# A two-layer transformer-like block in float32: state space and second cross attention put into one phase

## The diff under test

The two phases become one. The four chunks are written out ahead of the first pair of the cross attention, in another order: recurrence of chunk i, residual and statistics of chunk i - 1, the taps of chunk i + 1, the combination of chunk i, the two normalisations of chunk i - 1. The inner normalisation no longer measures the normalised tokens. With v the variance of r, the variance of the normalised tokens is v / (v + eps), so r is brought to the inner norm by one factor, (v (1 + eps) + eps^2) ** -0.5; both roots are taken from the one set of statistics and both normalisations read r. The first tap is made by ScalarE, which also makes 1 - decay as a sigmoid of the negated argument. The split of x into halves is made chunk by chunk; the first context is split by ScalarE and VectorE between the chunks. The queries of the first pair are made behind the last chunk's state output, ahead of its output product. The two last chunks' transposes and feature stores and the last one's normalisation stand between the first units of the first pair. Loads of the first context are issued by the same phase, and the loads for its second sequence and the DMA transposes are issued in the same stream as before, the latter only once all chunks' tokens are stored and turned. The loop over pairs keeps its instructions.

The diff, cut to its core (declarations of tiles and semaphores, the old phase and the bodies of some functions whose operations are those of the old phase are left out):

```diff
--- before.py
+++ after.py
...
-def state_space_phase(k):
...
-def cross_attention_phase(k):
+def state_cross_phase(k):
...
-    FIRST_BANKS = (6, 3, 4, 7)
+    FIRST_BANKS = (0, 1, 2, 3)
...
+    DECAY, XS, SEL, U, G = range(5)
+    DECAYED, KEPT, DRIVEN, SELECTED, U_DONE, G_DONE = range(6)
+    NA = 6
+    chunk_of = lambda v, i, n: v[:, i * n:(i + 1) * n, :]
...
+        PROJECTIONS = ((DECAY, k.wd1, N1), (XS, k.wsin1, N1), (SEL, k.wsel1, N1), (U, k.wi1, 128), (G, k.wg1, 128))
+        ACTIVATIONS = ((DECAY, decay, ACT.Sigmoid, k.bd1, 1.0), (DECAY, keep, ACT.Sigmoid, negated_bd, -1.0),
+                       (XS, xs, ACT.Tanh, k.bsin1, 1.0), (SEL, sel, ACT.Sigmoid, k.bsel1, 1.0),
+                       (U, u, ACT.Tanh, k.bi1, 1.0), (G, g, ACT.Sigmoid, k.bg1, 1.0))
+        split = lambda v: v.rearrange("p (b s) -> p b s", b=CB)
+        act_count = lambda i, x: i * NA + x + 1
...
-        def run(engine, step, prologue, epilogue):
+        def run(engine, step, prologue, epilogue, between=lambda s: None):
             prologue()
             for s in range(NU):
                 step(0, s, first=True)
+                between(s)
...
+            sp.dma_start(ctxT[:, :].unsqueeze(1), k.dram["ctxT"][0:1, :, :].rearrange("b d c -> d b c"))\
+                .then_inc(k.first_T_loaded, 16)
+            sp.dma_start(ctxP[:, :].unsqueeze(1), k.dram["ctxP"][0:1, :, :, :].rearrange("b q t d -> q b (t d)"))\
+                .then_inc(k.first_P_loaded, 16)
             sp.wait_ge(k.first_T_loaded, 16)
             sp.wait_ge(k.first_P_loaded, 16)
             load_T(0, 1)
+            sp.wait_ge(xT_ready, CHUNKS)
+            sp.wait_ge(tok_stored, CHUNKS)
...
+            def copy_h(i):
...
+            def roots(i):
+                pool.wait_ge(mean_var_ready, CK * (i + 1))
+                pool.tensor_scalar(spread_inner[:, :, :], mean_var[:, :, 1:2], 1.0 + EPS, EPS * EPS, ALU.mult, ALU.add)\
+                    .then_inc(spread_ready, 1)
+                pool.tensor_tensor(spread[:, :, :], mean_var[:, :, 1:2],
+                                   k.eps[:, :].unsqueeze(1).to_broadcast([128, CK, 1]), ALU.add).then_inc(spread_ready, 1)
+                power = k.minus_half[:, :].unsqueeze(1).to_broadcast([128, CK, 1])
+                pool.wait_ge(spread_ready, 2 * i + 2)
+                pool.wait_ge(xn_inner_ready, CK * i)
+                pool.tensor_tensor(root_inner[:, :, :], spread_inner[:, :, :], power, ALU.pow).then_inc(root_inner_ready, 1)
+                pool.wait_ge(xn_ready, CK * i)
+                pool.tensor_tensor(root[:, :, :], spread[:, :, :], power, ALU.pow).then_inc(root_ready, 1)
+            def keep_tokens(i):
...
+            pool.memset(hp[:, :, 0:1], 0.0).then_inc(pads_zeroed, 1)
+            pool.memset(hp[:, :, S + 1:S + 2], 0.0).then_inc(pads_zeroed, 1)
+            copy_h(0)
+            pool.tensor_scalar(negated_bd[:, :], k.bd1[:, :], -1.0, None, ALU.mult).then_inc(constants_set, 1)
+            pool.memset(ones[:, :], 1.0).then_inc(constants_set, 1)
+            pool.memset(z[:, :, S:SP], 0.0).then_inc(constants_set, 1)
+            copy_h(1)
             pool.tensor_copy(ident16[:, :], k.ident[:, :]).then_inc(ident16_ready, 1)
             pool.memset(on[:, :, :, :], 0.0).then_inc(on_zeroed, 1)
             pool.tensor_scalar(gated_bias[:, :], k.bout_row1x[:, :], k.gate_tanh[:, :], None, ALU.mult).then_inc(bias_ready, 1)
+            for i in range(1, CHUNKS):
+                if i + 1 < CHUNKS:
+                    copy_h(i + 1)
+                roots(i - 1)
+                if i + 1 < CHUNKS:
+                    keep_tokens(i - 1)
...
             pool.wait_ge(q_part_lo, NB)
             pool.sem_inc(q_hi_ready, 1)
             pool.sem_inc(q_lo_ready, 1)
+            keep_tokens(CHUNKS - 2)
+            roots(CHUNKS - 1)
+            keep_tokens(CHUNKS - 1)
             scale_c(0, 1)
...
+            def project_states(i):
+                pe.wait_ge(mixed_ready, i + 1)
+                pe.wait_ge(act_ready, i * NA)
+                for bank, w, n in PROJECTIONS:
+                    nc.tensor.matmul(psum[0:n, bank, 0:CT], w[:, :], mixed[:, :], start=True, stop=True).then_inc(proj_ready, 1)
+            def state_out(i):
...
+            def row(i):
...
+            def mix_out(i):
...
+            def turn_tokens(i):
+                pe.wait_ge(feat_stored, i)
+                pe.wait_ge(xn_inner_ready, CK * (i + 1))
+                for p in range(CK):
+                    done = nc.tensor.transpose(psum[:, 7, p * 128:(p + 1) * 128], xn_inner[:, p, :], k.ident[:, :])
+                done.then_inc(xT_ready, 1)
             def project(i, c, bank=7):
-                if isinstance(i, int) and i:
-                    pe.wait_ge(x_lo_ready, 2)
+                if not isinstance(i, int):
+                    pe.wait_ge(x_lo_ready, CHUNKS)
+                elif i:
+                    pe.wait_ge(x_lo_ready, i // CK + 1)
+                    pe.wait_ge(feat_stored, CHUNKS)
...
             def prologue():
+                pe.wait_ge(lowest_set, 1)
+                project_states(0)
+                pe.wait_ge(constants_set, 3)
+                for i in range(CHUNKS):
+                    if i:
+                        mix_out(i - 1)
+                    if i >= 2:
+                        turn_tokens(i - 2)
+                    state_out(i)
+                    row(i)
+                    if i + 1 < CHUNKS:
+                        project_states(i + 1)
                 pe.wait_ge(ident16_ready, 1)
                 pe.wait_ge(x_lo_ready, 1)
+                pe.wait_ge(act_ready, CHUNKS * NA)
                 for c in range(NB):
                     project(0, c, bank=FIRST_BANKS[c])
+                mix_out(CHUNKS - 1)
+            def between(s):
+                if s == 0:
+                    turn_tokens(CHUNKS - 2)
+                if s == 1:
+                    turn_tokens(CHUNKS - 1)
...
+            def taps(i):
+                dve.wait_ge(h_ready, i + 1)
+                dve.wait_ge(tap0_ready, i + 1)
+                nc.vector.scalar_tensor_tensor(split(tap1[:, :]), hp[:, :, 1:S + 1], k.mix_w1[:, 1:2], split(tap0[:, :]),
+                                               ALU.mult, ALU.add).then_inc(tap1_ready, 1)
+                dve.wait_ge(tap1_ready, i + 1)
+                dve.wait_ge(proj_ready, len(PROJECTIONS) * i)
+                nc.vector.scalar_tensor_tensor(split(mixed[:, :]), hp[:, :, 2:S + 2], k.mix_w1[:, 2:3], split(tap1[:, :]),
+                                               ALU.mult, ALU.add).then_inc(mixed_ready, 1)
+            def recurrence(i):
+                dve.wait_ge(act_ready, act_count(i, DRIVEN))
+                nc.vector.tensor_tensor(drive[:, :], keep[:, :], xs[:, :], ALU.mult).then_inc(drive_ready, 1)
+                nc.vector.memset(split(decay[:, :])[:, :, 0:1], 0.0).then_inc(reset_done, 1)
+                dve.wait_ge(drive_ready, i + 1)
+                dve.wait_ge(reset_done, i + 1)
+                nc.vector.tensor_tensor_scan(states[:, :], decay[:, :], drive[:, :], 0.0, ALU.mult, ALU.add).then_inc(states_ready, 1)
+                dve.wait_ge(states_ready, i + 1)
+                dve.wait_ge(act_ready, act_count(i, SELECTED))
+                dve.wait_ge(state_out_ready, i)
+                nc.vector.tensor_tensor(chosen[:, :], states[:, :], sel[:, :], ALU.mult).then_inc(chosen_ready, 1)
+            def combine(i):
...
+            def measure(i):
+                dve.wait_ge(out_ready, i + 1)
+                dve.wait_ge(xn_ready, CK * i)
+                nc.vector.scalar_tensor_tensor(r[:, :, :], chunk_of(k.x_tok, i, CK), 2.0,
+                                               psum[:, 6, :].rearrange("p (c d) -> p c d", c=CK), ALU.mult, ALU.add)\
+                    .then_inc(r_ready, 1)
+                dve.wait_ge(r_ready, i + 1)
+                for p in range(CK):
+                    nc.vector.bn_stats(moments[:, p, :], r[:, p, :]).then_inc(moments_ready, 1)
+                for p in range(CK):
+                    dve.wait_ge(moments_ready, CK * i + p + 1)
+                    nc.vector.bn_aggr(mean_var[:, p, :], moments[:, p, :]).then_inc(mean_var_ready, 1)
+            def normalise(i):
+                dve.wait_ge(root_inner_ready, i + 1)
+                dve.wait_ge(xT_ready, i)
+                for p in range(CK):
+                    nc.vector.tensor_scalar(xn_inner[:, p, :], r[:, p, :], mean_var[:, p, 0:1], root_inner[:, p, :],
+                                            ALU.subtract, ALU.mult).then_inc(xn_inner_ready, 1)
+                dve.wait_ge(root_ready, i + 1)
+                dve.wait_ge(tok_stored, i)
+                for p in range(CK):
+                    nc.vector.tensor_scalar(xn[:, p, :], r[:, p, :], mean_var[:, p, 0:1], root[:, p, :],
+                                            ALU.subtract, ALU.mult).then_inc(xn_ready, 1)
+            def x_low(i):
+                dve.wait_ge(x_hi_ready, i + 1)
```

(146 more changed lines are left out.)

208 lines of the change are left out of this document (11 added, 197 removed).

## The computation

```python
def _L1_attn_ref(x, ln_g, ln_b, mix_w, mix_b, ...):
    mu = jnp.mean(x, axis=-1, keepdims=True)
    var = jnp.mean(jnp.square(x - mu), axis=-1, keepdims=True)
    h = (x - mu) * jax.lax.rsqrt(var + eps) * ln_g + ln_b
    mixed = depthwise_conv_of_width_3(h, mix_w) + mix_b
    u = jnp.tanh(mixed @ Wi + bi)
    x_state = jnp.tanh(mixed @ Wsin + bsin)
    decay = jax.nn.sigmoid(mixed @ Wd + bd)
    select = jax.nn.sigmoid(mixed @ Wsel + bsel)
    states: state = decay * state + (1 - decay) * x_state, along the sequence
    y = select * states @ Wso + bso
    g = jax.nn.sigmoid(mixed @ Wg + bg)
    out = (g * y + (1.0 - g) * u) @ Wout + bout
    return x + out

def _L1_xattn_ref(x, context, ln_gamma, ln_beta, w_q, w_kv, w_out, b_out, gate):
    xn = _layernorm(x, ln_gamma, ln_beta)
    q = (xn @ w_q); k, v = jnp.split(context @ w_kv, 2, axis=-1)
    attn = jax.nn.softmax(jnp.einsum('bqhd,bkhd->bhqk', q * SCALE, k), axis=-1)
    out = jnp.einsum('bhqk,bkhd->bqhd', attn, v) @ w_out + b_out
    return out * jnp.tanh(gate[0])

x = _layernorm(x + _L1_attn_ref(x, ...))
x = _layernorm(x + _L1_xattn_ref(x, ctx_1024, ...))
```

## Where the time went without the edit

| what | before |
|---|---|
| time, median of 3 | 1923.29 us |
| profiled execution, its own time | 1922.08 us |
| its span in the trace | 1920.4 us |
| TensorE matmul / VectorE / ScalarE / GpSimd busy, whole span | 1676.0 / 1582.6 / 1266.6 / 923.8 us |
| granted TensorE clock, mean | 0.947 of full |
| first state-space instruction on an engine (a GpSimd memset) | 558.30 us |
| last feature store of the state space (ScalarE), start | 631.66 us |
| first cross-attention instruction of an engine (ScalarE), start | 633.74 us |
| granted clock, 602 to 634 us / 634 to 643 us / 660 us on | 0.61 / 0.50 / 1.00 |
| VectorE in each chunk: first tap / keep / four inner aggregates | 0.51 / 0.38 / 0.41 us |

### Its profile

How to read it: one execution, slowest core, us unless ns; L and a number is a source line. 1 busy time by engine, 2 the same in 40 slices (tenths; PEclk the granted TensorE clock), 3 DMA queues, 4 the chain that set the end, 5 groups by cost and what they waited for, 6 DMA issues and landing times. The chain is left out here.

```text
span 1920.4 us, 34799 instructions
## 1 busy us (share of the span) xinstructions
PE 1676.0 (87%) x10393; PEld 1019.1 (53%) x10393; DVE 1582.6 (82%) x2949; ACT 1266.6 (66%) x2096; POOL 923.8 (48%) x721
## 2 busy tenths in 40 slices
PE   4887996889957589999999999999999999994997
PEld 2554665777732245445544544554554455453886
DVE  4985785877757699999999999999999999985887
ACT  2441332877722688878887887888788788864553
POOL 4640111363322774656657565565656657421333
PEclk9987998799977699999999999999999999997998
DMA  5202884211100399888898988988898898983231
GB/s 194 85 0 83 327 332 179 86 39 48 39 33 0 85 194 197 182 179 195 180 192 183 191 185 176 200 180 188 182 192 187 173 205 175 180 153 118 46 77 31
DMA packets 632267, 281.86 MB, mean 147 GB/s; under 512 B 601852, under 2 KB 606236, under 8 KB 631452
## 3 DMA queue, kind: packets, MB, share of 16 engines
q1 hardware_dynamic: 632204, 281.10, 63.1%
HBM read 129.02 MB, written 1.05 MB: 68 GB/s over the span
## 5 line engine op out<-in xcount | busy, mean ns | idle before, releaser
L2345 DVE SCALAR_TENSOR_TENSOR xa_h<-xa_psum,xa_rinv,xa_h 128x500 f16<-128x500 f32 x672 | 452.7, 729 | 0.9 <-ACT xa_h L2464 0.7
L2464 ACT ACTIVATE xa_h<-xa_psum,xa_rinv 128x1000 f16<-128x1000 f32 x448 | 370.6, 880 | 51.4 <-DVE xa_rinv L2336 51.1
L2448 ACT ACTIVATE xa_psum<-xa_psum,xa_bias,unscale_s 128x1500 f32<-128x1500 f32 x224 | 352.4, 1573 | 7.5
L2201 PE MATMUL xa_psum<-xa_c_hi,xa_q_hi 128*128 128x500 f16 x672 | 258.0, 384 | 56.5 <-DVE xa_h L2345 54.0
L2325 DVE TENSOR_REDUCE xa_psum<-xa_psum 128x1 f32<-128x1000 f32 x224 | 269.3, 1202 | 11.6 <-PE xa_psum L2203 11.5
L2226 PE MATMUL xa_psum<-xa_prT,xa_n_hi 128*128 128x512 f16 (+1 forms) x768 | 271.0, 353 | 3.4 <-issue 1.6
L2227 PE MATMUL xa_psum<-xa_prT,xa_n_hi 128*128 128x512 f16 (+1 forms) x768 | 270.9, 353 | 0.0
L2228 PE MATMUL xa_psum<-xa_prT,xa_n_lo 128*128 128x512 f16 (+1 forms) x768 | 270.8, 353 | 0.0
L2202 PE MATMUL xa_psum<-xa_c_lo,xa_q_hi 128*128 128x500 f16 x672 | 253.3, 377 | 0.0
L2203 PE MATMUL xa_psum<-xa_c_hi,xa_q_lo 128*128 128x500 f16 x672 | 253.1, 377 | 0.0
L2108 POOL TENSOR_SCALAR xa_ctxT<-xa_ctxT,scales 128x1500 f32<-128x1500 f32 x31 | 128.0, 4128 | 174.4 <-DMA xa_ctxT<-in_ctxT 174.0
(11 more groups left out here) (327 smaller groups left out, 3669.6 us busy)
## 6 DMA issues: line engine op xcount, KB each, us to landing
ctxN<-in_ctxP SPq DMA_DIRECT2D x16, 1536.0 KB, 9.4
xa_ctxP<-in_ctxP SPq DMA_DIRECT2D x32, 768.0 KB, 4.3
ctxT<-in_ctxT SPq DMA_DIRECT2D x16, 1500.0 KB, 6.3
xa_ctxT<-in_ctxT SPq DMA_DIRECT2D x32, 750.0 KB, 4.8
moe_spread<-weight_rows SPq DMA_DIRECT2D x16, 1024.0 KB, 8.4
xa_prT<-xa_h SPq DMA_TRANSPOSE x192, 5.5
up<-in_F_up SPq DMA_DIRECT2D x1, 2048.0 KB, 7.9
down<-in_F_down SPq DMA_DIRECT2D x1, 2048.0 KB, 12.0
```

The source lines that it names most:

```text
L2201: nc.tensor.matmul(out, qh, c_hi[:, b, a:z], start=True, stop=False)
L2345: nc.vector.scalar_tensor_tensor(low, psum[:, bank + a:bank + z, 0:W], rinv[:, s % 2, :], high, ALU.mult, ALU.subtract).then_inc(h2_ready, 1)
L2448: nc.scalar.activation(psum[:, bank:bank + 3, 0:W], psum[:, bank:bank + 3, 0:W], ACT.Exp, bias=bias[:, s % 2, :], scale=k.unscale_s[:, :], ...
L2464: nc.scalar.activation(h[:, H_SLOT[s], 0, a * W:z * W].rearrange("p (a c) -> p a c", c=W), psum[:, bank + a:bank + z, 0:W], ACT.Identity, ...
```

## Expected

The prediction took chains of dependent steps, not one engine, as the bound where the change acts. Later chunks 10 + first chunk 1 + seam 15 - given back 6 = 20 us saved: 1903.5 us, range 1897 to 1911.

## On the chip

New time over old: 0.982, so faster.

The changed kernel takes 1886.68 us (median of 4 runs, 1885.84 to 1890.61) where the kernel before took 1922.85 us beside it; the ratio is 0.982, with a 95% interval of 0.9808 to 0.9833. That is 36.2 us less; 20 us less were forecast, and the range ended 10 us above what was measured. The profiled execution has a span of 1885.4 us against 1920.4 us, so 35.0 us have to be found in the trace.

A forecast was written before the change was run, and what follows sets the result against it.

The forecast's parts named there:

- the seam: From last z to first scores of the cross attention: 23.8 us shrinks to perhaps 9 us, 15 us saved.
- what is given back: Last chunk's normalise, two transposes and two feature stores between the cross attention's first units: 6 us charged.
- VectorE's remaining 10.1 us: VectorE's work per state-space chunk after the change: 12.3 us less 2.2 us, leaving about 10.1 us.
- TensorE's 11.4: TensorE's busy time per state-space chunk, 11.4 us of 15.9, at a granted clock of 0.74.
- handovers: Allowance in each state-space chunk beyond VectorE's 10.1 us and TensorE's 11.4 us, giving 12.5 us a chunk.
- the three later chunks: State-space chunks after the first: period 15.9 us down to 12.5, saving 3 x 3.4 = 10 us.
- The first chunk: First of the four state-space chunks: about 1 us saved.
- The clock as a rival: Chunks shortened by TensorE's fuller clock; posed in an experiment, 1887 to 1890 us for the old order; no chance given.
- the direction: Whole kernel: faster by over 0.2%, chance 0.94.
- VectorE's lighter work: State-space chunks: inner statistics and aggregates dropped, first tap and keep moved to ScalarE; 2.2 us less VectorE a chunk.
- a steady loop that is unchanged: Cross attention's steady loop: no change forecast, 0 us.

## Review

### Why the prediction was wrong, and what the time went to

**Main cause of the outcome.** The kernel got 36.2 us faster by two things above all: VectorE, whose chain sets the length of a state-space chunk, hardly stands still in it any more (the order of the work alone is worth 10.6 us), and the first queries of the cross attention no longer wait for the last chunk's end (10.5 us). The forecast was 20 us. In the traces 35.0 us are saved, 15.0 more than forecast: 6.0 of them in the chunks (17.0 instead of 11), 2.8 at the seam (17.8 instead of 15), 3.9 in what is given back (2.1 instead of 6), and 2.3 us in stretches where nothing was forecast. From the first projection to the first scores 34.8 us are saved, and four runs split them:

| part | saved | shown by |
|---|---|---|
| one root, inner statistics gone | 6.6 us | put alone into the kernel before |
| first tap and 1 - decay on ScalarE, chunks written out | 2.9 us | what lies between that run and the merged kernel with the old order (its transposes ahead of the projections), up to the last z; not tried alone |
| order of the chunk | 10.6 us | old order put back into the merged kernel, transposes ahead of the projections |
| no barrier, the next stage's set-up done early, inner normalisation first | 4.3 us | what lies between the one-root run and the merged kernel with the chunks' ends first, last z to first scores; not tried alone |
| queries and their split ahead of the last chunk's end | 10.5 us | chunks' ends put ahead of the queries |

The chain of the parts was chosen by us: the 2.9 and the 4.3 us are differences between runs that differ in more than one thing. Of the 4.3 us, the traces of those two runs put 1.4 ahead of the last feature store (10.1 and 8.7 us from the last z to its start) and 2.9 behind it (10.6 and 7.7 us to the first scores). In the kernel before, GpSimd still had 3.3 us of set-up to do behind the barrier, 634.48 to 637.81 us, directly ahead of the split of the queries.

**What set a chunk's period: the step that failed.** The prediction held VectorE's remaining 10.1 us and TensorE's 11.4 us a chunk against each other, let TensorE's stand as the floor, and added handovers to 12.5 us. Measured, the distances from one chunk's combination z to the next one's are 8.3, 10.0 and 10.6 us (the first without a normalisation, the last with the 1.75 us of the context's low half in place of the taps), and the three later chunks saved 17.4 us where 10 were forecast. VectorE's figure was near: it is busy 9.63 us of 10.00 in a whole chunk. TensorE's 11.4 us were its busy time at a granted clock of 0.74; in that chunk the clock was 0.83 and the same work took 8.98 us, so it was no floor. The allowance for handovers was the other mis-sized term: 2.4 us over VectorE's work, where less than 0.4 us is left in that chunk. That VectorE's work sets the length is shown by adding to it: with 1.74 us of idle work put into each of three chunks, 5.2 us, the last z came 6.4 us later, the added work in full and 1.1 us of waiting for TensorE.

This could in part be read from the kernel before. One of its chunks, busy times and then VectorE's waits:

```profile
590.90:606.80 15.90, 12.09 (x27) 4.85 (x27) 12.24 (x36) 3.86 (x6) 4.65 (x6) 0.71 0.00 0
```

```profile
DVE ss_xn L1815 <- POOL ss_rstd L1725: 1.5, 1, 1.5
DVE ss_r L1820 <- PE ss_psum L1759: 1.1, 1, 1.1
DVE ss_diff L1872 <- PE ss_psum L1783: 0.5, 1, 0.5
```

VectorE's waits add up to 3.1 us, and for each of them the new order has work to put there. TensorE's 12.09 us and VectorE's 12.24 us look alike, but TensorE's are stretched by a clock of 0.71 and by records that overlap their neighbours' (two matmuls of 448 columns are one entry of 1.70 us at the low level and of 0.92 us at the full one). The Trainium skill, in "Perfetto Trace Analysis", section "Identifying the Most-Contended Engine", says that matmul busy share is not a good measure of how close one is to the limit, because matmuls are pipelined, while for VectorE occupancy is a fair one. The run that left out the product of ones and bias row agrees: TensorE was busy 8.06 us of 9.90 in the chunk instead of 8.98 of 10.00, and the chunk stayed as long.

**The first chunk** was forecast to save 1 us and saved nothing up to its z: 10.45 us from the first projection instead of 10.04. In both kernels VectorE stands still in it (4.9 and 4.8 us) until ScalarE has loaded its table and made the activations. The taps of the next chunk now stand ahead of this z (the first projection of chunk 1 starts at 570.63 us, z at 571.86 us), and what that is worth shows in the next chunk's distance.

**The clock as a rival.** The granted clock rose from 0.71 to 1.00 and 0.83 in the chunks, so the shorter period could have been TensorE's. As a whole it is not. In the changed kernel no VectorE instruction of the chunks waits for TensorE, and added VectorE work comes out in full. With the old order put back VectorE waited 9.5 us that the new order covers, and of these 5.1 are for GpSimd's root and 3.3 for a state output that ran at the full level (entries of 1.01 us); only the 1.1 us for the output product stand behind entries at the low level (2.08 us). But the clock isn't free of effect either. In the whole chunk of the changed kernel TensorE is only just in time:

```profile
584.63 1.05 PE L2034 MATMUL xa_psum<-wout,ss_z 128*128 128x128 f32 x8
...
585.72 0.69 DVE L2312 SCALAR_TENSOR_TENSOR ss_r<-x_tok,xa_psum 128x512 f32<-128x512 f32 x1
```

The output product ends at 585.68 us, the residual that reads it starts at 585.72 us. In the kernel with added VectorE work the clock of that chunk was 0.77 instead of 0.83, and VectorE waited 1.14 us there. The bias row doesn't test this, since it stands where TensorE waits for VectorE anyway. So the period is VectorE's at the clock that was granted; how much of the gain would be left at the clock of the kernel before is not shown.

**The seam** was forecast to shrink because the first queries are made beside the last combination, and that mechanism held; its size was 2.8 us off. Forecast 9 us from last z to first scores, measured 5.9. With the chunks' ends put ahead of the queries it is 16.4 us. Of the 17.8 us saved that makes 10.5 for the overlap; 3.0 are the one root's and 4.3 the rest of the merging. What ends the wait for the first scores now is GpSimd's split of the queries, 602.21 to 606.5 us, behind its two roots, and no longer the last chunk's arithmetic.

**What is given back** was put at 6 us for the normalisations, transposes and stores between the first units, three times what it came to. It is 2.1 us up to the first stored output, and 2.0 us by the run that moves them away. Over all that follows the first scores even less is left of it: 1278.1 us before, 1278.7 after, and 1277.7 to 1280.1 in the profiles of all eight kernels. Most of that work falls where the first unit waits anyway. Timeline of the changed kernel:

```profile
611.26 1.11 DVE L2327 TENSOR_SCALAR ss_xn_inner<-ss_r,ss_mean_var,ss_root_inner 128x128 f32<-128x128 f32 x4
...
611.70 1.28 ACT L2429 ACT_TABLE_LOAD   x1
612.29 1.11 DVE L2332 TENSOR_SCALAR ss_xn<-ss_r,ss_mean_var,ss_root 128x128 f32<-128x128 f32 x4
...
612.99 1.57 ACT L2429 ACTIVATE xa_psum<-xa_psum,xa_bias,unscale_s 128x1500 f32<-128x1500 f32 x1
613.31 0.68 DVE L2338 SCALAR_TENSOR_TENSOR xa_x_lo<-x_feat,scales,xa_x_hi 128x448 f16<-128x448 f32 x1
...
614.72 0.15 DVE L2226 TENSOR_SCALAR xa_total<-xa_rs 128x1 f32<-128x1 f32 x1 [0.73 <-ACT xa_psum L2429]
```

VectorE normalises the last chunk while ScalarE loads its table and makes the first exponential, and still waits 0.73 us for it. What is left as a price comes behind it: two feature stores and their high halves on ScalarE (1.4 us each time, ahead of an exponential) and two low halves on VectorE (1.13 and 1.93 us). No run splits the 2.1 us between them.

**What held:** the direction, VectorE's lighter work (2.2 us less a chunk were forecast; in a whole chunk it went from 12.24 to 9.63 us), and a steady loop that is unchanged (1044.3 and 1042.7 us from first stored values to the last output product, 0.15% apart; not explained).

### What to carry to other kernels

In a chain that goes back and forth between engines, take the busiest in-order engine whose work isn't pipelined, add the waits that the trace puts in front of its instructions, and ask of each wait whether the new order has work to put there. Where it has for all of them, the period is that engine's busy time and needs no allowance for handovers: here 9.63 us of 10.00, where an allowance of 2.4 us a chunk was 7 of the 15 us by which the forecast fell short. A second engine's busy time is no floor when its clock can rise with the shorter period (11.4 us at 0.74, 8.98 at 0.83), but look where its result is wanted: here it came 0.04 us ahead. A seam between two stages is worth looking at when the next stage's start hangs on one small part of the last: of 23.8 us here the overlap saved 10.5, and work and a barrier taken out of it 7.3. Work put behind that start is cheap while the new pipeline fills: the ends of the last chunks cost 10.5 us ahead of the first queries and 2 us behind the first unit.

### What the runs showed of the hardware that was not expected

GpSimd operations of four elements a partition take very different times by what VectorE does beside them. From the timeline of the changed kernel:

```profile
597.73 1.75 DVE L2356 SCALAR_TENSOR_TENSOR xa_c_lo<-xa_ctxT,scales,xa_c_hi 128x1500 f16<-128x1500 f32 x1
...
597.90 1.63 POOL L1875 TENSOR_SCALAR ss_spread_inner<-ss_mean_var 128x4 f32<-128x4 f32 x1 [3.46 <-DVE ss_mean_var L2320]
...
607.45 0.19 POOL L1875 TENSOR_SCALAR ss_spread_inner<-ss_mean_var 128x4 f32<-128x4 f32 x1
```

The same instruction takes 0.19 us alone and 1.63 us beside a VectorE operation with two inputs in SBUF, ending 0.05 us after it (599.53 and 599.48 us). It goes the other way too: a low half of x, 0.68 us at 613.31 us, took 1.93 us at 624.67 us beside GpSimd's 3.04 us of the context's low half, and both ended within 0.5 us (626.60 and 626.13 us). The Trainium skill, in "SBUF — State Buffer", section "Who interferes with whom", says that a VectorE instruction with two SBUF inputs contends with a GpSimd instruction that reads SBUF, and that one waits for the other's whole length instead of sharing; these two pairs agree. In this kernel it isn't free: the 1.63 us stand ahead of chunk 2's roots, and those ahead of the split of the queries that the first scores wait for.
